# A transformer layer with routed experts on one core: one power per group, expert rows added onto the output by indirect DMA, clearing spread over three engines, first loads reordered

## The chip, the core and the metric

The program runs on one core of a Trainium2 chip. The metric is the device time of one execution in microseconds. TensorE (PE, with its weight loads as PEld), VectorE (DVE), ScalarE (ACT) and GpSimd (POOL) run their own instruction streams; SyncE (SP) issues the plain DMAs, GpSimd the indirect ones. The streams meet at semaphores that the program names.

## The reference

The input x has 32 sequences of 256 tokens with 128 features, so 8192 tokens. One attention layer with 16 heads of 8 is followed by a layer of 8 experts, of which each token takes its best 2.

```python
x = x + attention(layernorm(x), W_Q, W_K, W_V, W_O)      # causal, with a slope per head on the distance
z  = layernorm(x)
xn = z * rsqrt(mean(z * z) + eps) * ln_w                 # eps = 2**-23
vals, idx = top_k(xn @ Wg + bg, 2)
w  = softmax(vals)                                       # two weights per token
x  = x + sum over the two experts e of  w_e * ((silu(xn @ W1a_e + b1a_e) * (xn @ W1b_e + b1b_e)) @ W2_e + b2_e)
```

## The kernel before

**Attention part.** Image n is one sequence; two tiles of 128 tokens make an image, and 64 tiles `xs` hold all of x on the chip. A software pipeline `schedule` runs `iteration(i, h, even)` for i from -3 to 35 with two halves h; images 6 to 25 run in a loop, the rest is written out. In iteration i, TensorE makes the first pass of scores of image i + 1 (`for_max`, from `km` and `dense`), the second pass of image i (`for_exp`, from `qm` and `dense`), projects image i + 2, and does the output projection of image i - 2. The projections go to DRAM (`write_roles`) and come back in other layouts (`read_masked`, `read_dense`), 16 DMAs of 96 KB an image on SP's queue. VectorE takes the row maxima (`maxima`), ScalarE the exponentials (`weights`).

**Start.** SP loads the constants, the first four images (one DMA), all weights and constants, then the routing constants. VectorE clears all of `km` and GpSimd all of `qm` (128 x 8192 fp32 each) before anything else in their streams; VectorE then waits for all routing constants (`wb_loaded`) ahead of the first `normalise`.

**Routing, inside the attention part.** Every two images form a group of four tiles. `scale_group(i + 1)` on GpSimd turns the variances into the scale of the rows with seven linked small operations, two of them powers (`dev_chain`). VectorE makes the scaled rows (`scaled_rows`, L645) into the buffer `xrows`, which the group before must have left (`scattered`); TensorE transposes them (`transpose_rows`, L882) and computes the router's logits. In the next, odd iteration VectorE picks the two experts in 12 small steps (`pick_step`) and, in `places_of_rows`, the slot of each row (`slot_now`, L708). Then GpSimd scatters the rows to `expert_inputs` in DRAM, eight indirect DMAs of 128 rows a group (`send_rows`, L462). In GpSimd's stream `scale_group` for the next group stands ahead of these sends.

**Expert part.** 39 slots of 512 rows, each of one expert, padded with empty rows. In slot j TensorE runs four blocks `hidden(0..3)` of six matmuls (L1298), the transposes of the next slot's rows (L1308) after the first, and the output matmuls of the slot before (L1319, 32 of them) after the second. ScalarE applies Silu to each block (L1189), VectorE multiplies (L1234), adds the output bias into `ys` (L1263), and GpSimd scatters `ys` by four indirect DMAs to `expert_outputs` (L1161); `ys` has two buffers, and VectorE takes the row numbers of the next user of a buffer (L1243) only when the scatter of its last user has landed (`y_scattered`). Block c of slot j needs VectorE's product of block c - 2.

**Mix.** After the last slot, both results of each token are loaded in their order (L1135), weighted on ScalarE (L1203) and VectorE (L1276), added to `xs` (L1281) and stored (L1139), four tiles at a time.

## Time and profile before

| what | value |
|---|---|
| median of three runs | 1139.09 us |
| their range | 1138.95 to 1150.76 us |
| profiled execution, its own time | 1140.71 us |
| its span | 1138.9 us |
| mean granted TensorE clock | 0.927 |
| busy: PE / DVE / ACT / POOL | 947.2 / 729.7 / 506.9 / 359.7 us |

The span is that of one execution, so the sum for the change is made against 1140.71 us. Busy shares are means over stages that have different limits; each stage has to be read by itself, from the rows that are listed further down.

### The profile page before, as it was taken

What the parts mean: (1) busy time and instruction counts of PE and PEld (TensorE: products, weight loads), DVE (VectorE), ACT (ScalarE), POOL (GpSimd) and SP (SyncE); (2) the same over time, 40 slices, a digit from 0 to 9 for tenths busy, and PEclk for the clock granted to TensorE, in tenths of its full rate; (3) what the DMA queues carried; (4) which work ended last, traced back from release to release, by engine and by line L of the source; (5) the groups of instructions that cost most, each with busy time, mean ns of one, the idle gap of its engine ahead of it and who ended that gap; (6) DMA issues with size and microseconds to landing.
All of it is one profiled execution on the core that took longest, in us unless ns stands there. A gap on an engine that the chain in (4) does not pass through costs nothing. (4 is left out here: it accounts for less than half of the span.)

```text
span 1138.9 us, 25577 instructions
## 1 busy us (share of the span) xinstructions
PE 947.2 (83%) x7172; PEld 733.4 (64%) x7237; DVE 729.7 (64%) x2005; ACT 506.9 (45%) x958; POOL 359.7 (32%) x467
## 2 busy tenths in 40 slices
PE   1589998889889888988798840899999999999930
PEld 0356766666566666666576530688888888888830
DVE  3457776678677677877677643465656565656538
ACT  0155554455445455555455510444444444444425
POOL 4000141342143134313422355144444444434320
PEclk9799998899899899999999965899999999999975
DMA  5655552454344345545644233321111111111139
GB/s 128 186 167 182 148 162 89 127 159 131 124 141 135 115 135 155 152 120 158 200 134 141 83 137 127 133 57 56 56 56 56 56 56 56 56 56 56 37 122 342
DMA packets 105859, 136.30 MB, mean 120 GB/s; under 512 B 15236, under 2 KB 69892, under 8 KB 105412
## 3 DMA queue, kind: packets, MB, share of 16 engines
q1 hardware_dynamic: 96728, 116.88, 34.2%
q0 software_dynamic: 9088, 18.89, 5.0%
q8 instruction: 21, 0.34, 0.1%
q14 instruction: 22, 0.18, 0.1%
HBM read 86.43 MB, written 52.72 MB: 122 GB/s over the span
## 5 line engine op out<-in xcount | busy, mean ns | idle before, releaser
L583 DVE TENSOR_REDUCE negmax<-sc 128x2 f32<-128x512 f32 (+1 forms) x384 | 246.1, 683 | 58.7 <-PE sc L860 55.4
L1298 PE MATMUL ab_ps<-xhl,w_now 128*128 128x512 f32 x936 | 236.1, 401 | 3.2 <-DVE w_now L1257 2.7
L499 ACT ACTIVATE pk<-sc 128x512 f32<-128x512 f32 x384 | 208.9, 598 | 64.9 <-PE sc L860 58.8
L1161 POOL DMA_INDIRECT expert_outputs<-ys,result_now x156 | 149.2, 957 | 247.8 <-DVE ys L1263 210.2
L1298 PEld LDWEIGHTS ab_ps<-xhl,w_now 128*128 128x128 f32 x936 | 171.4, 190 | 37.0 <-DVE w_now L1257 4.0
L1189 ACT ACTIVATE sa<-ab_ps,bias_now 128x512 f32<-128x512 f32 x156 | 107.6, 690 | 191.8 <-PE ab_ps L1298 188.9
L1234 DVE SCALAR_TENSOR_TENSOR hT<-ab_ps,bias_now,sa 128x512 f32<-128x512 f32 x156 | 116.9, 750 | 100.8 <-ACT sa L1189 80.0
L860 PE MATMUL sc<-km,dense 128*128 128x512 f32 x384 | 148.3, 468 | 17.7 <-DMA dense<-roles 17.7
L1319 PEld LDWEIGHTS y_psb<-w,hT 128*128 128x128 f32 x1248 | 145.3, 192 | 4.6 <-issue 1.4
L1319 PE MATMUL y_psb<-w,hT 128*128 x1248 | 145.7, 275 | 1.0 <-DVE hT L1234 1.0
L860 PE MATMUL sc<-qm,dense 128*128 128x512 f32 x384 | 145.9, 462 | 0.0
L426 POOL TENSOR_SCALAR var_eps<-mean_var 128x2 f32<-128x2 f32 x32 | 6.1, 191 | 381.1 <-DVE mean_var L554 380.2
L462 POOL DMA_INDIRECT expert_inputs<-xrows,slot_now x112 | 109.1, 974 | 39.7 <-issue 39.7
L505 ACT COPY oT<-x 128x512 f32<-128x512 f32 x64 | 37.6, 587 | 158.1 <-PE x L873 158.1
L831 PE MATMUL sc<-cb 128*128 128x256 bf16 x512 | 101.1, 276 | 2.4 <-DVE negmax L583 2.4
L870 PE MATMUL x<-pk,va 128*32 128x256 f32 x1024 | 85.9, 409 | 0.0
L860 PEld LDWEIGHTS sc<-km,dense 128*128 128x128 f32 x384 | 64.8, 197 | 30.5 <-DMA dense<-roles 20.0
L828 PE MATMUL sc<-cb 128*128 128x512 bf16 x192 | 65.5, 397 | 10.1 <-issue 7.6
L860 PEld LDWEIGHTS sc<-qm,dense 128*128 128x128 f32 x384 | 64.2, 194 | 11.1 <-issue 0.6
L831 PEld LDWEIGHTS sc<-cb 128*128 128x128 bf16 x512 | 45.1, 99 | 25.2 <-issue 15.6
L1263 DVE TENSOR_TENSOR ys<-y_psb,b 128x512 f32<-128x512 f32 x39 | 27.0, 692 | 44.3 <-PE y_psb L1319 44.3
L873 PE MATMUL x<-pk,va 128*32 128x128 f32 x1024 | 54.0, 284 | 0.0
(131 smaller groups left out, 1183.3 us busy)
## 6 DMA issues: line engine op xcount, KB each, us to landing
dense<-roles SPq DMA_DIRECT2D x256, 96.0 KB
roles<-hi SPq DMA_DIRECT2D x64, 256.0 KB
km<-roles SPq DMA_DIRECT2D x128, 96.0 KB
qm<-roles SPq DMA_DIRECT2D x128, 96.0 KB
xg<-expert_inputs SPq DMA_DIRECT2D x39, 264.0 KB, 2.8
roles<-lo SPq DMA_DIRECT2D x32, 256.0 KB
yg<-expert_outputs SPq DMA_DIRECT2D x32, 256.0 KB, 4.1
xs<-in_dram SPq DMA_DIRECT2D x8, 512.0 KB, 3.8
```

The lines of the kernel that those rows point to most:

```text
L462: nc.gpsimd.indirect_dma_start(xs_dram, bass.IndirectOffsetOnAxis(slots[:, choice, t:t + 1], 0), rows[:, t, choice, :], None).then_inc(sca ...
L499: nc.scalar.activation(out.rearrange("p g q -> p (g q)"), bank2(u, b), ACT.Exp).then_inc(exp_ready, 1)
L583: reduce(dst, src, AX.X, ALU.max, negate=True).then_inc(max_ready, 1)
L828: nc.tensor.matmul(bank, ident_bf, pattern, start=True, stop=False, skip_group_check=True)
L831: nc.tensor.matmul(diag, ident_bf, pattern[:, 0:2 * P], start=True, stop=False, skip_group_check=True)
L860: nc.tensor.matmul(bank_of(u, b), dense[:, par, p, w, b if u == 0 else u - 1, block], moving, start=False, stop=True, skip_group_check=Tru ...
L870: nc.tensor.matmul(X[1][32 * head:32 * head + 32, c * S:(c + 1) * S], va[:, par, 0, first_head + head, :], pk0[:, p, c, head, :], start=Tr ...
L1161: nc.gpsimd.indirect_dma_start(ys_dram, bass.IndirectOffsetOnAxis(result_now[:, 1 - s, t:t + 1], 0), ys[:, 1 - s, t, :], None).then_inc(y_ ...
L1189: nc.scalar.activation(sa[:, c % 2, :], ab_ps[c % 2][0][:, :], ACT.Silu, bias=bias_now[:, s, c:c + 1]).then_inc(silu_ready, 1)
L1234: stt(hT[:, s, c, :], ab_ps[c % 2][1][:, :], bias_now[:, s, FC + c:FC + c + 1], sa[:, c % 2, :], ALU.add, ALU.mult).then_inc(h_ready, 1)
L1298: last_i = nc.tensor.matmul(ab_ps[c % 2][ab][:, :], w1_now[:, s, wpart, ab, c * P:(c + 1) * P], xhl[:, s, xpart, :], start=m == 0, stop=m ...
L1319: last_i = nc.tensor.matmul(y_psb[o][:, t * D:(t + 1) * D], hT[:, o, c, t * P:(t + 1) * P], w2[:, bass.ds(e[0] * F + c * D, D)], start=c = ...
```

## The change

Four things change. **The start:** the first image has a DMA of its own at the head of SP's queue, the next three follow after the constants and query and key weights; the clearing of `km` and `qm` is cut into halves by parity, of which VectorE clears the two of `km` (the second inside the pipeline), GpSimd the first of `qm`, ScalarE the second of `qm` by copying a zero; the constants of the routing are loaded at iteration 0 and waited for at iteration 1; later loads of x stand half an iteration later. **One power:** since the mean square of a normalised row is var / (var + eps), both roots are one: scale = (var * (1 + 2**-23) + 2**-23 * 1e-5) ** -0.5. VectorE forms the sum where it copied the variance, GpSimd takes one power. **The weights of the two experts** are computed per group: the gap of the two best logits on VectorE, an Exp of 128 x 4 on ScalarE at the end of the odd iteration's first half, and three small operations in `places_of_rows`; they travel with the rows. **The output:** SP stores each image's x with attention to `out` during the attention part; in the expert part VectorE also copies four weights a row of tiles, ScalarE multiplies `ys` by them (four operations of 128 x 128 between the third and the fourth Silu), and GpSimd scatters with an add onto `out`. It waits for the landing of the slot before where the expert changes (`must_land`), and for the slot three before otherwise. `expert_outputs`, its loads, the mix and the last stores are gone.

```diff
-                sp.dma_start(cf[:, :], const_f32).then_inc(w_loaded, 16)
-                load_x(0, XB, x_loaded[0])
-                sp.dma_start(wq[:, :], wq_in).then_inc(w_loaded, 16)
-                sp.dma_start(wk[:, :], wk_in).then_inc(w_loaded, 16)
+                load_x(0, 1, first_loaded)
+                sp.dma_start(cf[:, :], const_f32).then_inc(cf_loaded, 16)
...
+                sp.dma_start(wq[:, :], wq_in).then_inc(qk_loaded, 16)
+                sp.dma_start(wk[:, :], wk_in).then_inc(qk_loaded, 16)
+                load_x(1, XB - 1, x_loaded[0])
...
+                sp.dma_start(dense_dram, const_dense).then_inc(rows_copied, 16)
+                sp.dma_start(masked_dram, const_masked).then_inc(rows_copied, 16)
+                sp.dma_start(cb[:, :], const_bf16).then_inc(w_loaded, 16)
                 sp.dma_start(wv[:, :], wv_in).then_inc(w_loaded, 16)
...
+                def set_rows(m):
+
+                    sp.wait_ge(keys_zero, m + 1)
                     sp.dma_start(km[ROLES:ROLES + 2, m, :, :, :, :].rearrange("r p g c s -> r (p g c s)").bitcast(fp32),
-                                 masked_dram[0:2, :]).then_inc(rows_set, 16)
+                                 masked_dram[0:2, :]).then_inc(rows_set[m], 16)
+                    sp.wait_ge(queries_zero[m], 1)
                     sp.dma_start(qm[ROLES + 4:ROLES + 4 + 2 * NG, m, :, :, :, :].rearrange("r p g c s -> r (p g c s)").bitcast(fp32),
-                                 masked_dram[2:, :]).then_inc(rows_set, 16)
-
...
+                        sp.sem_inc(turn_s, 1)
+                        sp.dma_start(x1_rows[:, bass.ds(i - 2, 1), :],
+                                     xs[:, bass.ds(NT * (i - 2), NT), :].rearrange("p (b t) d -> p b (t d)", t=NT)
+                                     ).then_inc(x1_stored, 16)
...
-                    link(nc.gpsimd.tensor_scalar(dev[0][:, :], var_now[:, :], 1.0, EPS, ALU.mult, ALU.add))
-                    link(tt(dev[1][:, :], dev[0][:, :], half, ALU.pow))
-                    link(tt(dev[2][:, :], dev[1][:, :], dev[1][:, :], ALU.mult))
-                    link(tt(dev[3][:, :], dev[2][:, :], var_now[:, :], ALU.mult))
...
-                    link(nc.gpsimd.tensor_scalar(dev[4][:, :], dev[3][:, :], 1.0, RMS_EPS, ALU.mult, ALU.add))
-                    link(tt(dev[5][:, :], dev[4][:, :], half, ALU.pow))
-                    assert links[0] == 6
-                    tt(scale[:, :], dev[1][:, :], dev[5][:, :], ALU.mult).then_inc(scale_ready, 2)
+                    nc.gpsimd.tensor_tensor(scale[:, :], var_now[:, :], minus_half.to_broadcast([P, RT]),
+                                            ALU.pow).then_inc(scale_ready, 2)
...
+                def clear(m):
+                    nc.gpsimd.memset(qm[:, m, :, :, :, :].rearrange("r p g c s -> r (p g c s)").bitcast(fp32),
+                                     0.0).then_inc(queries_zero[m], 1)
...
+                clear(0)
...
+                act.wait_ge(nought_set, 1)
+                nc.scalar.copy(qm[:, 1, :, :, :, :].rearrange("r p g c s -> r (p g c s)"),
+                               nought[:, 0:1].to_broadcast([P, 2 * NG * 2 * S])).then_inc(queries_zero[1], 1)
...
-                        nc.vector.tensor_copy(best[:, choice, bass.ds(2 * group2, RT)], first[:, choice, :])
+                        if choice:
+                            tt(gate[0][:, :], first[:, 1, :], first[:, 0, :], ALU.subtract).then_inc(gap_ready, 2)
...
+                    dve.wait_ge(gap_exp, i - 3)
+                    link(ts_(gate[2][:, :], gate[1][:, :], 1.0, None, ALU.add))
+                    link(nc.vector.reciprocal(rows[:, :, 0, D + 1], gate[2][:, :]))
+                    tt(rows[:, :, 1, D + 1], rows[:, :, 0, D + 1], gate[1][:, :], ALU.mult)
+                    link(nc.vector.tensor_copy(slots[:, :, :], slot[:, :, :]))
...
+                def clear_keys(m):
+                    nc.vector.memset(km[:, m, :, :, :, :].rearrange("r p g c s -> r (p g c s)").bitcast(fp32),
+                                     0.0).then_inc(keys_zero, 1)
+
...
+                    if (i, h) == (FIRST + 1, 0):
+                        clear_keys(1)
+                    if (i, h) == (FIRST, 0):
+                        dve.wait_ge(x_loaded[0], 16)
+                    if (i, h) == (1, 0):
+                        dve.wait_ge(wb_loaded, 96)
+                        ts_(wg[:, :], wg[:, :], ln_w[:, 0:1], None, ALU.mult).then_inc(wb_scaled, 1)
+                        nc.vector.tensor_copy(next_rows[:, :], region_starts)
...
+                nc.vector.memset(same_expert[:, 0:1], 0.0)
+                link(tt(same_expert[:, 1:n_], expert_f[:, 1:n_], expert_f[:, 0:n_ - 1], ALU.is_equal))
+                stt(must_land[:, :], same_expert[:, :], -64.0, landed_rows, ALU.mult, ALU.add).then_inc(order_known, 1)
...
+                def landing_needed(first, n):
+                    return nc.values_load_multi_w_load_instructions(must_land[0:1, bass.ds(first + 1, n)], [pool.engine],
+                                                                    min_val=64, max_val=64 * SLOT_TILES)[1]
+
+                def iteration(k, s):
+                    o, slot = 1 - s, 2 * k + s - 1
+                    known = isinstance(slot, int) and slot < 3
+                    landed = 64 * k if known else landing_needed(slot, 1)[0]
+                    pool.wait_ge(y_weighted, slot + 1)
+                    pool.sem_inc(turn, 1)
+                    if not known or slot > 0:
+                        pool.wait_ge(y_scattered[s], landed)
                         pool.sem_inc(turn, 1)
-                        for t in range(4):
-                            nc.gpsimd.indirect_dma_start(
-                                ys_dram, bass.IndirectOffsetOnAxis(result_now[:, 1 - s, t:t + 1], 0),
-                                ys[:, 1 - s, t, :], None).then_inc(y_scattered[1 - s], 16)
-                slot_schedule(pool, iteration, load=False)
+                    for t in range(4):
+                        nc.gpsimd.indirect_dma_start(
...
+                pool.wait_ge(x1_stored, 16 * NB)
+                pool.wait_ge(order_known, 1)
...
+                        if last and c == 2:
+                            act.wait_ge(y_ready, j)
+                            for t in range(4):
+                                last_a = nc.scalar.activation(ys[:, 1 - s, t, :], ys[:, 1 - s, t, :], ACT.Identity, bias=0.0,
+                                                              scale=gate_now[:, 1 - s, t:t + 1])
+                            last_a.then_inc(y_weighted, 1)
...
+                        nc.vector.tensor_copy(result_now[:, o, :], result_next[:, o, :])
+                        nc.vector.tensor_copy(gate_now[:, o, :], gate_next[:, o, :]).then_inc(next_moved, 1)
...
-                def load_results(q, m):
-                    for choice in range(2):
-                        rows = ys_dram[choice * TILES * P:(choice + 1) * TILES * P, :].rearrange("(p t) d -> p t d", p=P)
-                        sp.dma_start(yg[:, m, choice, :, :], rows[:, bass.ds(QT * q, QT), :]).then_inc(y_loaded[m], 16)
...
-                def mix(k, m):
-                    q = 4 * k + m
-                    dve.wait_ge(y_loaded[m], 32 * (k + 1))
-                    for t in range(QT):
-                        tile = bass.ds(QT * q + t, 1)
-                        last = stt(yg[:, m, 0, t, :], yg[:, m, 0, t, :], weight[:, 0, tile],
-                                   xs[:, tile, :].rearrange("p a d -> p (a d)"), ALU.mult, ALU.add)
-                    last.then_inc(half_mixed, 1)
-                    dve.wait_ge(half_mixed, q + 1)
-                    dve.wait_ge(second_weighted, q + 1)
```

What stands now in GpSimd's stream in the attention loop, ahead of a group's sends. Before, the rows of `scale_group` but its last:

```order
L97 REGISTER_ALU [waits mv_saved]
L445 TENSOR_SCALAR dev<-var_now 128x4 [waits xf_ready]
L439 ISA
L446 TENSOR_TENSOR dev<-dev,cf 128x4 [waits dev_chain]
L439 REGISTER_ALU
L447 TENSOR_TENSOR dev<-dev 128x4 [waits dev_chain]
L439 REGISTER_ALU
L448 TENSOR_TENSOR dev<-dev,var_now 128x4 [waits dev_chain]
L439 REGISTER_ALU
L450 TENSOR_SCALAR dev<-dev 128x4 [waits dev_chain]
L439 REGISTER_ALU
L451 TENSOR_TENSOR dev<-dev,cf 128x4 [waits dev_chain]
```

Behind these follow L453 and the sends, the first of them waiting for `slots_ready`. The same place in the stream now:

```order
L455 TENSOR_TENSOR rstd<-var_eps,cf 128x2 [waits var_ready]
L98 REGISTER_ALU [waits mv_saved]
L463 TENSOR_TENSOR scale<-var_now,cf 128x4 [waits xf_ready]
L477 DMA expert_inputs<-xrows,slot_now 73216x132 [waits slots_ready]
L477 DMA expert_inputs<-xrows,slot_now 73216x132 x3
```

Six of the seven linked operations ahead of the sends are gone.

VectorE's stream in `places_of_rows`, in the attention loop and behind it: the rows that follow the sum of the slots, now (before, the cast to `slot_now` came right behind L707, the reduce, here L733):

```order
L733 TENSOR_REDUCE slot<-places 128x8 [waits chain_c]
L736 TENSOR_SCALAR gate<-gate 128x4 [waits gap_exp,chain_c]
L737 RECIPROCAL xrows<-gate 128x4 [waits chain_c]
L738 TENSOR_TENSOR xrows<-xrows,gate 128x4 [waits chain_c]
L739 CAST slot_now<-slot 128x8
```

Three operations and two links stand ahead of the cast that frees the sends.

ScalarE's stream in the expert loop, one slot, from the copy of the expert's weights to the last Silu, before:

```order
L1179 ACTIVATE w_now<-w,ln_w 128x1024
L1188 REGISTER_ALU
L1189 ACTIVATE sa<-ab_ps,bias_now 128x512 [waits ab_done]
L1188 REGISTER_ALU
L1189 ACTIVATE sa<-ab_ps,bias_now 128x512 [waits ab_done]
```

The same stretch of ScalarE's stream now:

```order
L1220 ACTIVATE w_now<-w,ln_w 128x1024
L1229 REGISTER_ALU
L1230 ACTIVATE sa<-ab_ps,bias_now 128x512 [waits ab_done]
L1235 ACTIVATE ys<-ys,gate_now 128x128 [waits y_ready]
L1235 ACTIVATE ys<-ys,gate_now 128x128 x3
L1229 REGISTER_ALU
L1230 ACTIVATE sa<-ab_ps,bias_now 128x512 [waits ab_done]
```

The four weightings stand between the third and the fourth Silu of a slot, with a wait for VectorE's `ys`.

## Rows read from the trace of the kernel before

**Rows 1.** Windows: attention loop, experts; PE, PEld, DVE, ACT, POOL busy, clock, DMA share, GB/s

```profile
130.00:641.00 511.00, 459.01 (x3969) 324.54 (x4014) 373.86 (x1219) 257.57 (x538) 161.91 (x243) 0.96 0.46 138
720.00:1092.00 372.00, 370.53 (x2326) 329.05 (x2325) 221.75 (x385) 167.49 (x233) 145.41 (x152) 1.00 0.18 53
```

**Rows 2.** Timeline of the start: start us, us, engine, line, operation, idle before

```profile
0.70 6.92 POOL L479 MEMSET qm<- 128x8192 f32 x1 [0.29 <-POOLq L1389]
2.48 6.88 DVE L712 MEMSET km<- 128x8192 f32 x1 [2.36 <-issue]
9.33 0.45 DVE L550 BATCH_NORM_STATS2 stats<-xs 128x6 f32<-128x128 f32 x2
...
10.71 0.72 POOL L429 TENSOR_TENSOR rstd<-var_eps,cf 128x2 f32<-128x2 f32 x1
...
21.14 0.23 DVE L719 TENSOR_SCALAR wg<-wg,ln_w 128x8 f32<-128x8 f32 x1 [10.86 <-DMA bg<-in_dram]
```

**Rows 3.** Who waited for whom: total us, times, longest

```profile
DVE xrows L645 <- DMA expert_inputs<-xrows,slot_now: 36.9, 10, 5.8
PE x L882 <- DVE xrows L645: 36.2, 13, 5.3
```

**Rows 4.** Timelines of one group's sends: GpSimd, VectorE, TensorE and SP's queue

```profile
435.33 1.01 POOL L446 TENSOR_TENSOR dev<-dev,cf 128x4 f32<-128x4 f32 x1 [0.15 <-POOL dev L445]
436.09 0.17 DVE L708 CAST slot_now<-slot 128x8 uint32<-128x8 f32 x1
438.71 0.20 POOL L453 TENSOR_TENSOR scale<-dev 128x4 f32<-128x4 f32 x1
439.50 1.06 POOL L462 DMA_INDIRECT expert_inputs<-xrows,slot_now  x1 [0.59 <-issue]
...
448.45 0.96 POOL L462 DMA_INDIRECT expert_inputs<-xrows,slot_now  x1 [0.30 <-issue]
450.11 0.65 SPq L405 DMA_DIRECT2D qm<-maxT  x1
452.51 1.11 DVE L645 TENSOR_SCALAR xrows<-xs,mv_all,scale 128x128 f32 x4 [3.15 <-DMA expert_inputs<-xrows,slot_now]
453.68 0.66 PE L882 MATMUL x<-cf,xrows 128*128 128x128 f32 x4 [2.24 <-DVE xrows L645]
455.73 1.55 SPq L362 DMA_DIRECT2D qm<-roles  x4
```

**Rows 5.** Windows from one group's transposes to the next

```profile
376.01:416.46 40.45, 36.93 (x302) 25.78 (x307) 28.87 (x95) 19.63 (x41) 12.58 (x19) 0.92 0.44 132
416.46:453.68 37.22, 33.65 (x302) 23.78 (x307) 28.78 (x95) 19.63 (x41) 12.57 (x19) 1.00 0.47 143
```

**Rows 6.** Timeline of one slot of the expert loop

```profile
904.90 0.69 DVE L1263 TENSOR_TENSOR ys<-y_psb,b 128x512 f32<-128x512 f32 x1 [1.23 <-PE y_psb L1319]
905.48 0.69 ACT L1189 ACTIVATE sa<-ab_ps,bias_now 128x512 f32<-128x512 f32 x1 [3.24 <-PE ab_ps L1298]
...
906.87 0.69 ACT L1189 ACTIVATE sa<-ab_ps,bias_now 128x512 f32<-128x512 f32 x1 [0.70 <-PE ab_ps L1298]
...
907.68 0.75 DVE L1234 SCALAR_TENSOR_TENSOR hT<-ab_ps,bias_now,sa 128x512 f32<-128x512 f32 x1 [0.64 <-ACT sa L1189]
...
909.07 1.63 PE L1298 MATMUL ab_ps<-xhl,w_now 128*128 128x512 f32 x6
...
910.52 0.16 DVE L1243 COPY result_now<-result_next 128x4 uint32<-128x4 uint32 x1
```

**Rows 7.** The scatter of the experts' rows: ns, and landing

```profile
L1161 POOL DMA_INDIRECT expert_outputs<-ys,result_now x156: 952/958/967, 735.1 to 1098.2; - x156
DMA to landing us min/median/max: 2.2/2.2/2.2
```

**Rows 8.** Timeline of the end: the last scatter, the first weighting of the mix

```profile
1098.19 0.96 POOL L1161 DMA_INDIRECT expert_outputs<-ys,result_now  x1 [0.31 <-issue]
...
1104.27 1.28 ACT L1203 ACTIVATE yg<-yg,weight 128x128 f32<-128x128 f32 x4 [16.31 <-DMA yg<-expert_outputs]
```

202 lines of the change are left out of this document (93 added, 109 removed).

## The prediction

> **What bounds the kernel now.** I read first the windows by stage. In the attention loop TensorE is busy 459 of 511 us, at a mean granted clock of 0.96; in the expert loop 370.5 of 372 us at 1.00 [rows 1]. So the experts are bound by TensorE without a gap, and anything that opens a gap there is paid in full; the attention loop has 52 us of gaps. The timeline of the start says what TensorE waits for before its first matmul at about 22 us: VectorE and GpSimd clear their tiles until 9.4 and 7.6 us, the statistics begin at 9.33, and VectorE then stands for 10.86 us until the last routing constant has landed, right before the first `normalise`, at about 21.4 [rows 2]. The table of waits names the gaps of the attention loop: TensorE stood 36.2 us in 13 pieces ahead of the transposes of the scaled rows, and VectorE 36.9 us ahead of making these rows, for the landing of the group's scatter before [rows 3]. The timeline of the end shows the last scatter issued at 1098.19; the rest up to 1138.9 is the mix, on no path with TensorE [rows 8].
>
> **The start.** VectorE's first piece is half as long, 3.44 of 6.88 us, and so is GpSimd's, 3.46 [rows 2]: the statistics begin at about 9.33 - 3.44 + the small operations, say 6.0. From there to the ready `rstd` the trace took 2.1 us (9.33 to 11.43), so the first `normalise` can start near 8.2 instead of 21.3, since the routing constants are waited for much later. ScalarE's copy of a zero over 4096 elements costs at most 8 times a Silu of 512, 8 x 0.69 = 5.5 us [rows 6], from 2.5 to 8.0, and ScalarE has nothing to do before the first transposes come, about 9.5. VectorE's second piece of 3.4 us stands where it waited some 9 us for the first scores. SP's five early DMAs and the two of `set_rows` fit in its waits for landings. All behind the first `normalise` is the same chain of DRAM round trips, shifted: 13.1 us. Bounds: 11 (a memset at an unlucky place) to 14.
>
> **One power, and the sends.** GpSimd's `scale_group` runs from 435.0 to 438.9, and the first send follows at 439.50; the slots were ready at 436.26, so the sends waited for GpSimd's own chain, 3.2 us [rows 4]. Now the power (1.01 us) ends at 436.0, ahead of the slots. These become later: two linked operations at 0.32 us and one of 0.1, so 0.75 us, to 437.0. The first send follows 0.6 us behind, as it did, at 437.6: 1.9 us earlier, and so is the last of the eight, which are 1.26 us apart. VectorE waited 3.15 us there and TensorE 2.24 [rows 4]; the 13 waits of TensorE lie between 0.65 and 5.3 us, and all but one are at least 2.0 [rows 3]. The last send took 4.06 us from its issue to VectorE's start (448.45 to 452.51), where in the expert part a landing takes 2.2 [rows 4, 7]: it lands among SP's reads, so an earlier send may land more than 1.9 earlier. Per group I take 1.9 us, and for three long or short ones together 2 more: 12 x 1.9 less one group at the loop's end, whose wait shows no scatter as its releaser = 21, and 2, so 23 us; bounds 15 to 29.
>
> Against it stand 0.75 us on VectorE in the odd iteration. TensorE's next need of the bank behind it comes 1.4 us after the maxima are done, so this is hidden; without that cover it would cost 16 x 0.75 = 12 us. VectorE's subtraction replaces a copy, ScalarE's Exp of 128 x 4 falls before a stretch in which ScalarE waits 2 us: nothing. SP's extra store (one DMA an image; at most the 0.65 us that the maxima's DMA takes to issue) stands ahead of the maxima's DMA at 450.11, and SP's queue is then free until 455.73 [rows 4]; its 4 MB are 3% of the traffic. It waits for `x1_ready`, which VectorE has given 6 us before SP comes to it. Nothing, at most 3 us.
>
> **The clock.** Of the periods between two groups' transposes, those with a granted clock of 0.92 take 40.45 us and those with 1.00 take 37.22, with TensorE busy 36.93 against 33.65 us for the same 302 matmuls [rows 5]: 3.2 us for each fall to the lower level. Four such falls followed waits of 2.4 to 3.0 us at these transposes. With waits of 0.4 to 1.1 us, three of the four should go: 10 us. Bounds 0 and 16, since waits of 2.2 to 2.7 us elsewhere had no fall behind them, and the busier floor of 33.7 us is reached anyway.
>
> **The tail of the attention part.** The last group's scaled rows waited 2.3 us for the scale; then the sends are back to back. The chain of seven is shorter there too, less 0.75 us for the weights: 1 us.
>
> **The experts.** ScalarE's third Silu ends at 906.17; `ys` is ready at 905.59, so the four weightings follow at once, 1.28 us for four of this size [rows 6, 8], to 907.48, and the fourth Silu starts at 907.50 instead of 906.87. The product behind it then ends at 908.43 + 0.63 = 909.06; with some 0.15 us of signalling TensorE can take it at 909.2, and it wants it at 909.07 [rows 6]: 0.15 us in each of 38 slots, 6 us lost. If the weightings overlap better than the rows of the mix, nothing is lost; if each cost 0.39 us end to end, 0.4 us a slot or 15. VectorE's two copies of 0.16 us have slack of microseconds. GpSimd starts 1.9 us later and its queue is free for half of the slot's 9.5 us: four sends at 1.26 us fill 5.0.
>
> What the trace doesn't show is a scatter that adds. From below it costs what the plain one does: 0.96 us and 2.2 us to land [rows 7]. For an upper bound: the buffer's next use asks for the landing at 910.52 and each slot takes 9.52, so from the first send (896.88 + 1.9) there are 11.7 us for what takes 3.8 + 2.2 = 6.0 plain. Up to twice the plain duration in issue and landing is thus free; I take that it is within it, as 512 rows a slot leave the DMA engines at a busy share of 0.18 [rows 1]. The order at a change of expert asks for the landing of the slot before, which was issued 9.5 us earlier: free under the same bound, and seven times at most.
>
> The Trainium skill ("Collectives: The Full Stack", section "The bandwidth ceiling: the fold count and why AG ≠ RS ≠ AR") says that an adding transfer reads two sources for each write and so runs at half the rate of a copy. No row of the trace before shows an adding transfer; by this rule the landing would grow within the bound, and the sum would lose at most the last landing's growth, about 1 us.
>
> **The end.** The last send goes out at 1098.19 + 1.5 for the weightings and lands 2.2 us later, 1101.9, where the span ended at 1138.9 [rows 7, 8]: 37.0 us. For an adding landing, up to another 2.2 us, and GpSimd's closing of its queue, which no row prices and which I bound by twice that, I take off 2: 35 us; bounds 31 to 37.
>
> **Sum.** 13.1 + 23 + 10 + 1 - 6 + 35 = 76 us off the profiled execution's 1140.7, so 1064.6; its own time stood 1.6 us above the median of the runs, so 1063 us.
>
> **Rivals.** (a) *The falls of the clock stay and the sends gain little.* For: a wait of 4 us or more at the loop's ends remains, and falls don't follow the length of a wait strictly [rows 5]. Then 10 and some 8 of the 23 are missing: 1081. (b) *The adding scatter is the bound of the expert part.* A queue or an engine that takes more than 9.5 us for four adding sends, or 11.7 from first send to landing, sets the pace. At 3 times the plain issue, four sends take 4 x 2.9 + 0.3 x 4 = 12.7 us, 3.2 more than the slot: 39 x 3.2 = 124 us more, 1187 us, slower than before. It decides against the change from 11.5 us a slot on (76 us over 39 slots are 1.95 us). Against it: issuing cost 952 to 967 ns in all 156 cases whatever ran beside it [rows 7], and the addition is the DMA engines' work. At 2.4 times, 1120. (c) *The change does more:* no loss in the experts, all four falls gone: 1052. (d) *The weightings hold ScalarE 0.4 us a slot:* 1072, a part of the forecast's range.
>
> **How the numbers follow.** Forecast with (d): 0.62; (a) 0.2; (c) 0.1; (b) with a time between 1090 and 1128: 0.04, above: 0.04. The range of eight in ten goes from (c)'s side, 1048, to beyond (a), 1092. A measurement of this kernel tells 1% (11 us) from no change: faster by over 1% 0.94, within 1% 0.02, slower 0.04.
>
> **What would show it.** In the trace after: the first TensorE matmul at 9 us instead of 22; the first send of a group under 1.5 us behind the cast to `slot_now` instead of 3.4; TensorE's waits at these transposes about 1 us or gone; period of two images 35.4 us; a slot of 9.6 to 9.7 us with a wait of TensorE on `hT`; adding sends below 2 us each; the span ending some 4 us after the last send. It would be wrong if adding sends are slow to issue or to land, if VectorE's longer `places_of_rows` or DRAM reads take the wait's place in the attention loop, or if the start's chain waits for a load that now stands later in the queue.

## The result, and the profile after

| | before | after |
|---|---|---|
| median | 1144.92 us of 4 runs (1139.09 of the first 3) | 1051.7 us of 4 |
| range | 1138.95 to 1160.44 us | 1050.39 to 1053.42 us |
| ratio | | 0.9203, 95% interval 0.9132 to 0.9273 |
| profiled execution: span, granted clock | 1138.9 us, 0.927 | 1051.6 us, 0.955 |

Ratios and their intervals, here and below, go by the executions within 1.5% of the fastest of the same kernel, so that 1160.44 us is left out.

The changed kernel is faster by 8%, 11 us below the forecast of 1063 and inside its range. The first thing to read is where the 87.3 us between the two spans lie. The windows by stage give it: from the first to the last group's transposes of the attention part, from there to the experts, and the experts (columns: us, busy of TensorE, its weight loads, VectorE, ScalarE and GpSimd, granted clock, DMA share, GB/s). The rows of before for the same three stretches stand first; the last of them is in [rows 1].

```profile
134.65:641.38 506.73, 454.52 (x3922) 321.22 (x3972) 369.77 (x1205) 254.50 (x532) 161.02 (x241) 0.96 0.46 138
641.38:720.74 79.36, 31.44 (x254) 22.55 (x257) 30.73 (x140) 15.85 (x29) 29.30 (x38) 0.62 0.42 145
```

```profile
126.87:586.24 459.37, 437.80 (x3921) 311.28 (x3972) 375.25 (x1232) 254.44 (x545) 134.67 (x163) 0.99 0.55 161
586.24:664.03 77.79, 30.32 (x255) 22.11 (x256) 30.71 (x145) 16.18 (x32) 25.36 (x26) 0.62 0.46 153
664.00:1037.00 373.00, 371.62 (x2325) 329.33 (x2324) 227.65 (x462) 206.63 (x384) 238.72 (x151) 1.00 0.36 49
```

The start gave 7.8 us (134.65 against 126.87), the attention loop 47.4, the tail 1.6; the experts cost 1.5 more (373.5 from 664.03 to the end of the last matmul, against 372.0), and the end gave 32.1 (14.1 us from there to the span's end, where it was 46.2). The loop is more than half of the gain, and it splits in one subtraction: TensorE is busy 16.7 us less for the same work, of which the clock is some 15 (below), and stands 30.6 us less.

The start, from its timeline:

```profile
1.76 3.47 DVE L744 MEMSET km<- 128x4096 f32 x1 [0.80 <-issue]
2.05 3.60 ACT L563 CAST qm<-nought 128x4096 fp32r<-128x4096 f32 x1
...
7.26 0.60 DVE L585 TENSOR_SCALAR xn<-xs,mean_var,rstd 128x128 f32<-128x128 f32 x2 [1.19 <-POOL rstd L455]
...
8.01 0.66 PE L1055 MATMUL x<-cf,xn 128*128 128x128 f32 x2 [8.01 <-DVE xn L585]
...
12.08 0.39 SPq L398 DMA_DIRECT2D roles<-hi  x1
...
13.10 0.44 SPq L402 DMA_DIRECT2D roles<-lo  x1
13.59 0.45 SPq L335 DMA_DIRECT2D km<-masked_rows  x1
...
15.97 1.55 SPq L382 DMA_DIRECT2D km<-roles  x4
17.56 1.61 SPq L375 DMA_DIRECT2D dense<-roles  x4
...
24.70 1.19 PE L908 MATMUL sc<-km,dense 128*128 128x512 f32 x2 [12.21 <-DMA dense<-roles]
```

The first normalise comes at 7.26 us instead of some 21.4 behind the wait for `bg` [rows 2]: 14 us, more than forecast. But the first scores come at 24.70 instead of 35.98, 11.3 us earlier: the trip of the first image's roles through memory, from the first write's issue to the first scores that use what was read back, takes 12.6 us where it took 9.8. In the trace of before it stood as follows (first scores at 35.98):

```profile
26.17 0.38 SPq L378 DMA_DIRECT2D roles<-hi  x1
...
27.18 0.42 SPq L382 DMA_DIRECT2D roles<-lo  x1
27.65 0.51 SPq L304 DMA_DIRECT2D xs<-in_dram  x1
29.95 1.57 SPq L362 DMA_DIRECT2D km<-roles  x4
```

The second image's trip grew in the same way, from 9.8 us (40.92 to 50.72) to 12.9 (29.52 to 42.42).

In the attention loop the table of waits has lost the row of 36.2 us [rows 3]; what is left of it is one wait at the loop's end:

```profile
PE x L930 <- DVE xrows L670: 5.4, 1, 5.4
```

One group's sends, from the timelines of GpSimd, VectorE and SP's queue [rows 4]:

```profile
388.10 1.01 POOL L463 TENSOR_TENSOR scale<-var_now,cf 128x4 f32<-128x4 f32 x1
...
389.89 0.16 DVE L739 CAST slot_now<-slot 128x8 uint32<-128x8 f32 x1
...
390.95 1.05 POOL L477 DMA_INDIRECT expert_inputs<-xrows,slot_now  x1 [1.83 <-DVEq L741]
...
399.89 0.96 POOL L477 DMA_INDIRECT expert_inputs<-xrows,slot_now  x1 [0.30 <-issue]
400.57 1.57 SPq L382 DMA_DIRECT2D km<-roles  x4
...
403.05 1.12 DVE L670 TENSOR_SCALAR xrows<-xs,mv_all,scale 128x128 f32 x4 [0.40 <-DMA expert_inputs<-xrows,slot_now]
```

The first send is issued 1.06 us behind the cast to `slot_now`, where it was 3.41, and VectorE waits 0.40 us instead of 3.15. From the last send to VectorE's start it is 3.16 us instead of 4.06. In the trace of before SP's queue held the reads of keys 1.7 us ahead of the last send (at 448.45 [rows 4]); now the last send goes out 0.7 us ahead of the reads of keys:

```profile
446.72 1.55 SPq L362 DMA_DIRECT2D km<-roles  x4
```

That a send lands sooner because of this order is my reading and not shown: no run moved the reads alone.

The clock, from the windows between one group's transposes and the next. Before, six of the thirteen periods had a lowered clock and a TensorE busy for 35.0 to 37.9 us instead of 33.7; the longest of them:

```profile
173.86:215.91 42.05, 37.92 (x302) 26.80 (x306) 28.86 (x95) 19.63 (x41) 12.58 (x19) 0.89 0.41 127
```

After, ten periods follow each other at 34.5 to 35.3 us and a clock of 1.00, and one fall is left, right behind the one long wait. Above an undisturbed period (a TensorE busy for 33.6 us before, 33.5 after, on average) the six lowered ones cost 19 us and the one that is left 4, so the clock's part is some 15 of the 16.7 us. The rest are undisturbed periods with 0.1 to 0.2 us less each; why, no run shows. The rows are those of a usual period, of that with the wait, and of the one behind it:

```profile
370.09:404.62 34.53, 33.44 (x304) 23.84 (x306) 29.02 (x96) 19.60 (x43) 10.54 (x13) 1.00 0.56 162
474.08:514.35 40.27, 33.60 (x303) 23.83 (x307) 29.32 (x97) 19.87 (x43) 10.54 (x13) 0.98 0.66 193
514.35:552.49 38.14, 37.29 (x303) 26.93 (x308) 29.12 (x94) 19.52 (x42) 9.62 (x11) 0.88 0.46 136
```

One slot of the expert loop [rows 6]. The four weightings stand between the third and the fourth Silu, and the fourth product ends at 804.83, 0.3 us ahead of TensorE's start at 805.13:

```profile
801.53 0.69 ACT L1230 ACTIVATE sa<-ab_ps,bias_now 128x512 f32<-128x512 f32 x1 [3.04 <-PE ab_ps L1311]
802.12 1.27 ACT L1235 ACTIVATE ys<-ys,gate_now 128x128 f32<-128x128 f32 x4
...
803.29 0.67 ACT L1230 ACTIVATE sa<-ab_ps,bias_now 128x512 f32<-128x512 f32 x1
804.08 0.75 DVE L1260 SCALAR_TENSOR_TENSOR hT<-ab_ps,bias_now,sa 128x512 f32<-128x512 f32 x1 [0.99 <-ACT sa L1230]
...
805.13 1.64 PE L1311 MATMUL ab_ps<-xhl,w_now 128*128 128x512 f32 x6
```

The adding scatter (ns: minimum, median, maximum, and the landing), for [rows 7]:

```profile
L1196 POOL DMA_INDIRECT out_dram<-ys,result_now x156: 1547/1548/2592, 680.3 to 1046.2; - x156
...
DMA to landing us min/median/max: 2.7/3.2/4.4
```

It takes 1.6 times the issue of the plain one and 1.0 us more to land. Four of them, 1.86 us apart, hold GpSimd 7.4 of a slot's 9.5 us. The end [rows 8]: the weightings of the last slot finish at 1039.68, GpSimd comes from the slot before, and its last send is issued at 1046.19, 5.4 us before the span's end at 1051.6:

```profile
1038.40 1.28 ACT L1235 ACTIVATE ys<-ys,gate_now 128x128 f32<-128x128 f32 x4 [5.64 <-DVE ys L1291]
...
1040.63 1.55 POOL L1196 DMA_INDIRECT out_dram<-ys,result_now  x1 [0.39 <-issue]
...
1046.19 1.55 POOL L1196 DMA_INDIRECT out_dram<-ys,result_now  x1 [0.31 <-issue]
```

### The profile page after: what moved, and what is told of

It is laid out like the page before. It is cut to its first block and busy times, and to the rows that moved or that the text cites. A ratio compares the mean times of both kernels' runs of the same rounds, so it can differ in the third digit from the quotient of the medians.

```text
span 1051.6 us, 25638 instructions
## 1 busy us (share of the span) xinstructions
PE 930.4 (88%) x7172; PEld 723.0 (69%) x7237; DVE 712.4 (68%) x2036; ACT 531.3 (51%) x1066; POOL 422.6 (40%) x372
## 3 DMA queue, kind: packets, MB, share of 16 engines
q0 software_dynamic: 26560, 17.09, 11.6%
## 5 line engine op out<-in xcount | busy, mean ns | idle before, releaser
L1196 POOL DMA_INDIRECT out_dram<-ys,result_now x156 | 247.9, 1589 | 154.1 <-DMA out_dram<-ys,result_now 60.8
L908 PE MATMUL sc<-km,dense 128*128 128x512 f32 x384 | 144.7, 458 | 26.1 <-DMA dense<-roles 26.1
L918 PE MATMUL x<-pk,va 128*32 128x256 f32 x1024 | 82.0, 393 | 0.0
L1220 ACT ACTIVATE w_now<-w,ln_w 128x1024 fp32r x39 | 44.5, 1141 | 24.7 <-issue 24.7
L1285 DVE SCALAR_TENSOR_TENSOR w_now<-w,ln_w,w_now 128x1024 fp32r<-128x1024 f32 x39 | 50.7, 1300 | 5.8 <-ACT w_now L1220 5.8
```

What stands on the lines that cost most here:

```text
L908: nc.tensor.matmul(bank_of(u, b), dense[:, par, p, w, b if u == 0 else u - 1, block], moving, start=False, stop=True, skip_group_check=Tru ...
L918: nc.tensor.matmul(X[1][32 * head:32 * head + 32, c * S:(c + 1) * S], va[:, par, 0, first_head + head, :], pk0[:, p, c, head, :], start=Tr ...
L1196: nc.gpsimd.indirect_dma_start(out_rows, bass.IndirectOffsetOnAxis(result_now[:, o, t:t + 1], 0), ys[:, o, t, :], None, bounds_check=TILES ...
```

## The experiments

Twelve kernels, in three groups that each ran on one chip. The medians of the kernel before were 1139.0, 1139.5 and 1137.8 us there, its single runs from 1121 to 1162; a few microseconds are therefore read from the stages of the traces rather than from medians of different chips, and a stage's difference is that of two executions.

### The attention loop: the one power alone, and the chain put back

The kernel before with

```diff
-                    link(nc.gpsimd.tensor_scalar(dev[0][:, :], var_now[:, :], 1.0, EPS, ALU.mult, ALU.add))
...
-                    tt(scale[:, :], dev[1][:, :], dev[5][:, :], ALU.mult).then_inc(scale_ready, 2)
+                    tt(scale[:, :], var_now[:, :], half, ALU.pow).then_inc(scale_ready, 2)
...
-                    nc.vector.tensor_copy(var_now[:, start:start + NT], mv1[:, :, 1]).then_inc(mv_saved, 1)
+                    ts_(var_now[:, start:start + NT], mv1[:, :, 1], 1.0 + RMS_EPS, RMS_EPS * EPS, ALU.mult,
+                        ALU.add).then_inc(mv_saved, 1)
```

> The kernel before with the one power alone; the start, the experts and the end stay as they were. Theory (GpSimd's chain of seven was what the transposes of each group waited for, and that wait, with the clock's falls that follow it, is all of the attention loop's gain): first to last group of transposes about 460 us instead of 506.7, all in all 43 to 49 us less than the kernel before. Rival (part of the loop's gain comes from elsewhere, as the removed copy of the best logits, the two weightings' inputs made in the loop or the stores of x1): only the 23 us of the waits that I counted, 1114 to 1118.

Measured: 1086.17 us (1085.9 to 1088.54), ratio 0.9644, interval 0.9574 to 0.9714; span 1086.7, 52.2 us less than that of the trace before. The loop took 455.5 us, 51.2 less. That trace is of an execution of 1140.71 us, and single runs of the kernel before go down to 1121 on this chip; by the ratio, taken on one chip, the chain is worth 40 us. So the theory's 43 to 49 us lie between the two measures, and the rival's 1114 to 1118 us fall. TensorE's wait at the transposes, from the table of waits:

```profile
PE x L875 <- DVE xrows L638: 4.7, 1, 4.7
```

and the window of the loop:

```profile
136.10:591.60 455.50, 444.98 (x3976) 311.94 (x3975) 373.74 (x1208) 253.43 (x532) 134.44 (x163) 0.99 0.51 153
```

The other direction, the changed kernel with the seven operations back:

```diff
-                    nc.gpsimd.tensor_tensor(scale[:, :], var_now[:, :], minus_half.to_broadcast([P, RT]),
-                                            ALU.pow).then_inc(scale_ready, 2)
+                    link(nc.gpsimd.tensor_scalar(dev[0][:, :], var_now[:, :], 1.0, EPS, ALU.mult, ALU.add))
...
+                    tt(scale[:, :], dev[1][:, :], dev[5][:, :], ALU.mult).then_inc(scale_ready, 2)
...
```

> The changed kernel with GpSimd's chain of seven operations put back and all else as changed. The other direction of the run beside it. Theory: 43 to 49 us more than the changed kernel, 1095 to 1101, TensorE idle 3 us or more at each group's transposes and the granted clock at 0.5 for some us behind it. Rival (the parts are not additive, since the loop now has slack elsewhere): 15 to 30 us more.

VectorE copies the variance again, as before. Measured: 1107.97 us, the median of four executions that lie far apart (1091.39, 1101.95, 1113.99 and 1121.91); the trace is of that of 1101.95, with a span of 1100.2, 48.6 us more than the changed kernel's 1051.6; the loop took 508.1 us, 48.7 more. The same two views, the waits

```profile
PE x L946 <- DVE xrows L686: 35.1, 13, 6.0
```

and the window:

```profile
125.20:633.30 508.10, 464.56 (x3976) 321.71 (x3975) 374.55 (x1231) 255.63 (x545) 161.15 (x241) 0.96 0.50 146
```

Both windows record 3976 matmuls, and TensorE is busy 19.6 us less in the first: the clock's part, between two kernels that differ in other things too. The wait of some 36 us stands in both kernels with the chain and in neither with one power. So the loop's gain is GpSimd's chain, its wait and the clock's falls behind it, and these runs show nothing else of the change that adds to it. The loop of 455.5 us is a little below the 456.1 to 460.0 of the eleven other traces without the chain, so what stands beside it in the changed kernel costs 4.5 us at most.

### The start: four runs on why the trip through memory grew

As the measure on the same chip, the changed kernel again.

> The changed kernel itself, once more, as the measure for the three runs beside it on the same chip: 1051.7 us (1050 to 1054), first scores at 24.7 us and first scores of the second image at 42.4.

Measured: 1053.82 us (1048.53 to 1055.67, 6 runs), ratio 0.9271, interval 0.9217 to 0.9326; span 1048.1. First scores at 25.93, the second image's at 43.13: the first trip took 13.8 us here and the second 12.2, so that one execution tells about 1 us.

The mask rows moved ahead of the images' writes:

```diff
+                set_rows(0)
...
-                    if h == 0 and i in (-2, -1):
-                        set_rows(i + 2)
...
+                    if isinstance(i, int) and (i, h) == (-1, 0):
+                        set_rows(1)
                     if h == 0 and within(i + 2):
                         write_roles(i + 2, par)
```

> The changed kernel with one thing moved: the transfers that set the mask rows of the first buffer are queued before the first image's roles are written, and those of the second buffer before the second image's, not between the write and the reads of each image. Nothing is left out. Theory R (these two transfers, 1.0 us of issue on the queue and their time on the DMA engines, stand in the round trip through memory and lengthen it): first scores at about 23 us instead of 24.7 and those of the second image about 1 us closer to them, in all 2 to 4 us less, 1048 to 1050. Theory X (the 512 KB loads of x that are queued among the reads take the DMA engines): under 1 us. Theory N (the round trip is longer only because all its transfers are of the first use): nothing.

Measured: 1047.91 us (1045.93 to 1051.85), ratio 0.9229, interval 0.9176 to 0.9281; span 1044.5. Five of its six times lie below five of the six of the run beside it. But the first scores came at 24.62, not at 23, and only the second image's moved clearly, to 40.10. SP's queue shows why the first did not:

```profile
9.29 0.33 SPq L335 DMA_DIRECT2D km<-masked_rows  x1
...
13.11 0.43 SPq L401 DMA_DIRECT2D roles<-lo  x1
17.69 1.57 SPq L381 DMA_DIRECT2D km<-roles  x4
```

From the issue of the last dense read that these scores need to the scores themselves it is 3.7 us now instead of 5.5, but from the issue of the write's last part to the first read 4.6 instead of 2.9. The trip as a whole is as long as it was, 12.5 us. For the second image, whose rows were set 5 us ahead of its write, it fell to 10.4.

The load of x moved behind the reads:

```diff
-                    if h == 1 and 1 <= i + 3 < NB // XB:
+                    if h == 1 and i == 0:
+                        load_x(2 * XB, XB, x_loaded[2])
+                    if h == 1 and 3 <= i + 3 < NB // XB:
                         load_x((i + 3) * XB, XB, x_loaded[i + 3])
...
+                    if isinstance(i, int) and (i, h) == (-1, 0):
+                        load_x(XB, XB, x_loaded[1])
                     if h == 0 and within(i + 2):
                         write_roles(i + 2, par)
```

> The changed kernel with one thing moved: the second load of x (512 KB) is queued after all reads of the first image's roles, not between those of keys and queries, and the third after those of the second image. Nothing is left out. Theory X (this load holds the DMA engines while the first scores wait for their rows): first scores at 22.0 to 23.0 us instead of 24.7, the second image's 1 to 2 us earlier too, 1047 to 1050 in all. Theory R (the mask rows do it): first scores within 0.5 us of 24.7, no change in the time.

Measured: 1053.17 us (1049.67 to 1056.55), span 1051.5; first scores at 24.72, the second image's at 41.54. Theory X falls for the first image.

Both moves at once:

> Both of the moves beside it at once. If each has its own part in the 2.7 us that the first round trip grew by: first scores at 21.5 to 22.5 us and 1045 to 1049 in all; if only one has, the time of that one alone; if neither, 1051.7 and first scores at 24.7.

Measured: 1052.29 us (1051.48 to 1057.56), span 1050.8; first scores at 23.88, the second image's at 41.72. There the second mask rows and the load of x are queued at 24.1 to 24.7, and the write issued at 28.9 behind them is read only from 35.55 on. What one trip gains, the next pays.

The mask rows as early as the clearing allows:

```diff
                 load_x(0, 1, first_loaded)
+                sp.dma_start(masked_dram, const_masked).then_inc(masked_copied, 16)
...
-                sp.dma_start(masked_dram, const_masked).then_inc(rows_copied, 16)
...
+                sp.wait_ge(masked_copied, 16)
+                set_rows(0)
                 sp.dma_start(wv[:, :], wv_in).then_inc(w_loaded, 16)
```

> The changed kernel with the transfers of the mask rows as early as the cleared buffers allow: the copy of the mask rows second in the queue, the rows of the first buffer set at about 6 us (behind DVE's clearing, which ends at 5.2), those of the second ahead of the second image's write. Nothing is left out. Theory R2 (these few-partition transfers slow whatever stands behind them: in the earlier run with them queued at 9.3 us the write to read gap grew from 2.9 to 4.6 us and the reads shrank by 1.8): now both round trips are near the 9.8 us of before, first scores at 22 to 23 us, second image's at 38 to 40.5, 1045 to 1049 in all. Rival (the first round trip is long for another reason, say the start's other loads, which still drain until 11 us): first scores stay at 23.9 us or later, only the second image gains.

The loads behind these transfers change places too: the copy of the dense rows now stands ahead of the load of the next three images, and `wv` and `wo` behind the mask rows. So this run does not move the mask rows alone.

Measured: 1046.78 us (1045.04 to 1049.2), ratio 0.9298, interval 0.9249 to 0.9346; span 1043.3, clock 0.960. First scores at 23.55, a trip of 11.5 us; the second image's at 40.17, one of 11.6.

```profile
5.32 0.32 SPq L326 DMA_DIRECT2D km<-masked_rows  x1
...
16.84 1.56 SPq L383 DMA_DIRECT2D km<-roles  x4
```

Between theory and rival: this order takes 1 to 2 us of what the first trip grew by (2.8 and 4.0 in the two traces of the changed kernel), and where the mask rows stand decides whether the write or the read pays. The other 1.7 us stay open. In this run the DMA engines were still at a busy share of 0.97 to 0.44 from 10 to 13 us, where the write starts; in the trace of before they moved nothing from 22 to 27 us. But loads of the start that press against the first write can't be the rest in the changed kernel itself: there the engines were almost idle when the write began, and the read followed the write as soon as before (2.9 us from the last part's issue to the first read, 2.8 before). All of its growth lies behind that first read, 8.7 us to the scores instead of 6.0. The windows of the changed kernel (the last two columns are DMA share and GB/s):

```profile
11.00:12.00 1.00, 1.00 (x5) 0.52 (x3) 0.13 (x1) 0.74 (x2) 0.00 (x0) 1.00 0.06 8
12.00:13.00 1.00, 0.50 (x2) 0.00 (x0) 0.57 (x1) 0.13 (x1) 0.00 (x0) 1.00 0.01 4
```

### The adding scatter: without the addition

```diff
                             ys[:, o, t, :], None, bounds_check=TILES * P - 1, oob_is_err=False,
-                            compute_op=ALU.add).then_inc(y_scattered[o], 16)
+                            ).then_inc(y_scattered[o], 16)
```

> The changed kernel with the addition taken out of the last scatter: rows overwrite the output, the check of bounds stays, and so the output lacks x1 and one expert's part. Theory A (the addition makes the send's issue on GpSimd 1.55 us instead of 0.95, and its landing 3.2 us instead of 2.2, and multiplies the packets by three): issue 0.95 to 1.0 us and landing about 2.2. Theory B (the issue is longer by the check of bounds): issue stays at 1.5 us, landing 2.2. In both the slot period stays at 9.5 us, since the sends were hidden, and the end gains 1 to 4 us: 1048 to 1051 in all.

Measured: 1048.25 us (1044.32 to 1049.93), ratio 0.9296, interval 0.9224 to 0.9369; span 1048.1.

```profile
L1196 POOL DMA_INDIRECT out_dram<-ys,result_now x156: 977/979/1912, 679.1 to 1043.3; - x156
...
DMA to landing us min/median/max: 2.1/2.2/3.2
```

Theory A: the addition is 0.57 of the 0.59 us by which the issue grew, and all of the landing's 1.0 us; the check of bounds is 0.02. From the first to the last matmul onto `y_psb` it took 364.3 us, and 364.2 with the addition: in the loop it is hidden entirely. From the last matmul's start to the span's end 12.1 us were left instead of 14.4: the addition's price on the path is those 2.3 us.

### ScalarE's weightings: none, and twice

None:

```diff
                             act.wait_ge(y_ready, j)
-                            for t in range(4):
-                                last_a = nc.scalar.activation(ys[:, 1 - s, t, :], ys[:, 1 - s, t, :], ACT.Identity, bias=0.0,
-                                                              scale=gate_now[:, 1 - s, t:t + 1])
-                            last_a.then_inc(y_weighted, 1)
+                            act.sem_inc(y_weighted, 1)
```

> The changed kernel without ScalarE's four weightings of a slot: what the addition's inputs lack is each expert's weight, and nothing else. Theory (the weightings are hidden: the fourth product ends 0.3 us before TensorE's second block of the next slot wants it, so that they cost no period): slot period 9.54 us as before, only the end is shorter by the last four, 1.3 us. Rival (my prediction's 0.15 us per slot, for a fourth Silu that comes 0.63 us later): 9.39 us per slot, 6 us and the 1.3 of the end, 1045 in all.

Measured: 1050.28 us (1047.32 to 1053.16), span 1045.5; 363.7 us from the first to the last matmul onto `y_psb`, 0.5 less than with them, and 13.1 us from there to the end instead of 14.4. The rival, my prediction's 6 us, falls: the weightings cost a slot 0.01 us.

Twice:

```diff
+                                nc.scalar.activation(scrap[:, t, :], ident, ACT.Identity, bias=0.0,
+                                                     scale=gate_now[:, 1 - s, t:t + 1])
```

> The changed kernel with ScalarE's work between the third and the fourth Silu doubled: behind each weighting stands a second one of equal size, from a constant tile into a scratch tile that nobody reads. Nothing is left out. Theory (the cover is 0.3 us wide at the fourth product): 1.27 us more on ScalarE are 0.9 to 1.0 us more per slot, period 10.5, 37 us more in all, 1089, with TensorE waiting for hT. Rival (buffers between the engines absorb it, as they absorbed the first four): period 9.6 or less, 1052 to 1056.

Measured: 1089.74 us (1087.49 to 1091.71), ratio 0.9604, interval 0.9545 to 0.9664; span 1085.7; the same distance is 400.8 us, 36.6 more. A slot takes 10.49 us, from one addition of the bias to the next, where it took 9.54. In the waits TensorE stands for the fourth product, 21.9 of these 36.6 us, which it never did in the changed kernel:

```profile
PE ab_ps L1314 <- DVE hT L1263: 21.9, 32, 0.7
```

From the start of the first weighting to that of the fourth Silu it is 2.35 us (800.60 to 802.95) where it was 1.17 (802.12 to 803.29): 1.18 us were added to the chain and 0.95 came through. So the cover is 0.2 to 0.3 us wide; what lies inside it is free and what lies beyond is paid.

### The order of the adding sends: always waiting

```diff
-                stt(must_land[:, :], same_expert[:, :], -64.0, landed_rows, ALU.mult, ALU.add).then_inc(order_known, 1)
+                stt(must_land[:, :], same_expert[:, :], 0.0, landed_rows, ALU.mult, ALU.add).then_inc(order_known, 1)
```

> The changed kernel with the order of the adding sends never relaxed: those of every slot wait until those of the slot two before them have landed, also where both are of one expert (one factor in the table of landings is 0 instead of -64). Nothing is left out. Theory (four sends take 7.4 of 9.5 us on GpSimd and land 3.2 us later, so the wait is over in most slots before the sends may start): no change in the period, 1050 to 1054. Rival (the wait pushes the sends into the next slot and ys is not free in time): a period of 10.6 us or more, 1090.

The expectation names the wrong slot: each slot then waits for the sends of the slot right before it. Measured: 1061.18 us (1060.25 to 1065.6), ratio 0.9359, interval 0.9299 to 0.942; span 1058.7. Both theories miss. From the first to the last matmul onto `y_psb` it took 367.5 us, 3.3 more, and from there to the end 20.5 instead of 14.4. The end:

```profile
1039.31 1.28 ACT L1235 ACTIVATE ys<-ys,gate_now 128x128 f32<-128x128 f32 x4 [5.64 <-DVE ys L1291]
...
1044.18 1.55 POOL L1196 DMA_INDIRECT out_dram<-ys,result_now  x1 [0.30 <-issue]
1047.71 1.55 POOL L1196 DMA_INDIRECT out_dram<-ys,result_now  x1 [1.98 <-DMA out_dram<-ys,result_now]
```

The weights of the last slot were done at 1040.59, but GpSimd was at the slot before until 1045.73, since four issues and a wait of 2.0 us make 9.1 of a 9.5 us slot (the first sends of the last two slots start at 1038.62 and 1047.71) and leave 0.4 to catch up with, and then it waited once more. The relaxed order is worth 7 to 9.5 us of the changed kernel's time.

### A version beyond both: sends by tile

The kernel with the mask rows first, and in it

```diff
-                            last_a.then_inc(y_weighted, 1)
+                                last_a.then_inc(y_weighted, 1)
...
+                        if t:
+                            pool.wait_ge(y_weighted, 4 * slot + t + 1)
+                            pool.sem_inc(turn, 1)
```

> The kernel with the mask rows queued first (the run of 1046.8 us) with one thing more: ScalarE signals each of the four weightings, not the last alone, and GpSimd waits for each before its send. Nothing is left out. Theory E (the last four sends start when GpSimd is done with the slot before, so their start doesn't move): 1045 to 1048, last send at the same distance from the last matmul. Rival F (the sends of each slot start 0.95 us earlier, the last ones too): 1 us less, 1046.

Measured: 1049.92 us (1047.97 to 1050.69), ratio 0.9247, interval 0.9204 to 0.929; span 1048.0. Rival F's mechanism is there: the weightings of the last slot start at 1035.64 and its first send goes out 1.35 us later, where behind all four it took 2.2 (1038.40 to 1040.63 in the changed kernel), and 13.5 us lie between the last matmul's start and the end instead of 14.4.

```profile
1036.99 1.55 POOL L1202 DMA_INDIRECT out_dram<-ys,result_now  x1 [0.38 <-ACT ys L1241]
```

But in this execution the attention part, which the edit doesn't touch, ended 5 us later (last transposes at 585.3 us against 580.3), and 0.9 us can't be seen in the time. The lowest median is that of the mask rows first, 1046.8 us, 5 us below the changed kernel's 1051.7 on another chip. The nearest comparison on one chip, 1047.9 against 1053.8 with the simpler move, suggests that setting these rows early is faster, but the run with both moves has them early too and took 1052.3; half a per cent is not shown by these runs.

## Why the prediction was right, and where a term was off

The time lay in the range and the mechanisms are those foretold, but five of the six terms were off by 3 to 8 us. Four gave 19 us more than forecast and two 8 less, so that the sum came as near as it did in part by luck. Forecast and measured:

| term | forecast (bounds) | measured |
|---|---|---|
| start | 13.1 (11 to 14) | 7.8 |
| waits at the transposes | 23 (15 to 29) | 30.6 |
| clock in the loop | 10 (0 to 16) | 16.7 (some 15 by the lowered periods) |
| tail | 1 | 1.6 |
| experts | -6 (-15 to 0) | -1.5 |
| end | 35 (31 to 37) | 32.1 |
| sum | 76 | 87.3 |

**The start: out of its bounds.** The step that failed is "all behind the first `normalise` is the same chain of DRAM round trips, shifted". The first normalise came 14.1 us earlier, but the first trip grew by 2.8 us and the second by 3.1; by the first group's transposes 7.8 were left. I had let SP's early DMAs and the two of `set_rows` "fit in its waits for landings": they fit in the queue, but the trip through memory beside them took longer. The mask rows are a part of this growth; for the second image, with them some 5 us ahead of its write, the trip took 10.4 us in one run and 11.6 in another, against 12.9 and 12.2 and the 9.8 of before. The rest is open.

**The waits: above their bounds.** GpSimd's first send went out 2.35 us sooner behind the cast, and the chain of the slots, from `place` to the cast, grew by 0.55 us (1.27 to 1.82): 1.8 us a group, where I had counted 1.9. What I had named only as a possibility is that they land sooner as well, 0.9 us of the last send's 4.06; in all it was 30.6 us over twelve groups, 2.6 each. By the run with one power alone and the one with the chain back nothing else had a part in it.

**The clock: at its upper bound.** I counted four falls and let three go, 3.2 us each. There were six lowered periods among thirteen, and the one that is left stands behind the wait of 5.4 us that remained, so five went. The price was right for four of the six [rows 5]; the other two cost 4.3 and 1.4 us. The count was wrong: I had looked at the falls behind waits of one length instead of listing the periods.

**The experts: the loss that did not come.** "0.15 us in each of 38 slots" rested on 0.15 us of signalling between a product's end and the matmul that uses it, on a chain that otherwise just met TensorE's want. The run without weightings gained 0.5 us in all, and the doubled ones showed a cover of 0.2 to 0.3 us that my reckoning had at nothing. The other 1.0 of the 1.5 us is not explained by the weightings: a slot takes 9.54 us with them and without them, where it took 9.52 before, which makes 0.8 us over the loop. What causes it no run shows.

**The adding scatter.** The bound held, up to twice the plain issue and landing is free: it came to 1.6 and 1.5 times, and the loop without the addition takes the same time. The Trainium skill ("Collectives: The Full Stack", section "The bandwidth ceiling: the fold count and why AG ≠ RS ≠ AR") says of the reducing step of a collective that it reads two sources for one write and so runs at half the rate of a copy. The landing's 3.2 against 2.2 us points the same way, with less than a doubling; that two reads are the reason here, no run shows.

**The end.** I had counted with the plain issue and took 2 us off for the landing. Three gaps between the last four sends at 1.86 us instead of 1.27 are 1.8 us, and from the last send to the end it took 5.4 us where I had left 4.2. By the run without the addition it cost 2.3 us of this. That GpSimd was busy with the slot before until 1040.25 cost nothing: the first of the last sends goes out 3.43 us behind the last matmul's start, and 3.41 in that run, where GpSimd had long been free.

Of the rivals (a), (b) and (d) fell. (c) gives the measured time, 1052, by another sum: it had no loss in the experts and four falls gone, where in fact waits and clock gave more still and the start less.

## What to carry to other kernels

When an engine waits for a landing, count the whole chain on the issuing engine ahead of the send, small operations included: here seven operations of 128 x 4 stood for 40 to 50 us, in the traces a third of it through the clock. List every period of a loop with its clock before saying how many falls a change removes. And a start that moves earlier does not move as a block: transfers that used to be done in a pause, as the mask rows here, can now stand inside the next round trip.

## What the hardware showed that I had not expected

- Issuing an indirect scatter that adds takes GpSimd 1.55 us where the same without the addition takes 0.98, and it lands after 3.2 us instead of 2.2.
- From the end of the last issue of an image's write until the read behind it could go it took 2.4 us where the mask rows stood behind the write (13.54 to 15.97), and 4.2 us where they stood 2.4 us ahead of it (13.54 to 17.69), for the same three transfers. In the second case the DMA engines were at a busy share of 0.17 and 0.02 from 16 to 18 us, so the read waited for the write's landing beside almost idle engines; why, no run shows.
- ScalarE copied a zero over 4096 elements in 3.60 us, about as long as a clearing of this size took VectorE (3.47) and GpSimd (3.51), where eight times a Silu of 512 would have been 5.5 us.
